# The first block's loads and work in another order, and twelve token tiles instead of fourteen counted ahead of the last block

## The diff under test

- **One queue.** SyncE's queue now carries nearly all loads of block 0. `in_net` is cut in two, with the second weights of the small networks (768 KB of the 1168) moved to its end and loaded after the gathers of `path_tab` have landed; the order behind that point is int_W2, rest of net, LoRA, x of blocks 1 and 2, rest of int_W1, int_W2T, x transposed, rest of the ids. ScalarE issues none of these any more.
- **Block 0.** TensorE does the small networks' first layer straight after the first transpose, and their second layer before the product terms; `lora(0)` comes after `layer2(0)`; six filler matmuls are gone. VectorE centres W2, and builds the shift table, before `products_h(0)`. ScalarE copies xT early, and builds `wx` after the LoRA split.
- **The copy of x to the output** moves from SyncE's queue in the round of expert 1 to ScalarE's, in block 3.
- **The last block.** `EARLY` is 12 token tiles instead of 14, so the tiles counted ahead end with block 5. They are chosen at the start of the last block, counted in the middle of its first layer, and their columns built before the last merge. Four tiles, not two, are left for after the last block. `low_part(n + 3)` follows `rstd_c(b)`.

```diff
-EARLY = TILES - KB
+EARLY = TILES - 2 * KB
@@ SyncE
+            sp.dma_start(net[:, 0:NET_W2], a.net[:, 0:NET_W2]).then_inc(S.net_in, 16)
             sp.dma_start(int_w1, ...).then_inc(S.w1_in, 16)
-            sp.dma_start(net, a.net).then_inc(S.net_in, 16)
             sp.wait_ge(S.path_in0, 16 * KB)
+            sp.wait_ge(S.net_in, 16)
+            sp.dma_start(int_w2v[:, :, 0:D], ...).then_inc(S.int_w2_in, 16)
+            sp.dma_start(net[:, NET_W2:], a.net[:, NET_W2:]).then_inc(S.net_in, 16)
+            sp.dma_start(lora_f, a.lora).then_inc(S.lora_in, 16)
+            sp.dma_start(xt_v[:, KB:3 * KB, :], ...).then_inc(S.x_third, 16)
             sp.dma_start(int_w1x, ...).then_inc(S.w1x_in, 16)
-            sp.dma_start(xt_v[:, KB:3 * KB, :], ...).then_inc(S.x_third, 16)
+            sp.dma_start(int_w2T, ...).then_inc(S.w1x_in, 16)
             sp.dma_start(xT[:, 0:2], xT_v[:, 0:2]).then_inc(S.xT_first, 16)
-            sp.dma_start(int_w2v[:, :, 0:D], ...).then_inc(S.int_w2_in, 16)
-            sp.dma_start(int_w2T, ...).then_inc(S.int_w2_in, 16)
+            sp.dma_start(ids_i[0:ROWS, FIRST_IDS:], ...).then_inc(S.onehot_ids_rest, 16)
...
-            sp.dma_start(xT[:, 2:], xT_v[:, 2:]).then_inc(S.xT_rest, 16)
             for src, parts in ((lora_h, high), (lora_l, low)):
                 ...
+            sp.dma_start(xT[:, 2:], xT_v[:, 2:]).then_inc(S.xT_rest, 16)
+            load_weights(1, (0,))
...
-                if e == 1:
-                    sp.dma_start(out[0:T, :], a.x).then_inc(S.out_in, 16)
-                    sp.dma_start(out[T:T + PAD, :], a.x[0:PAD, :]).then_inc(S.out_in, 16)
@@ GpSimd
+            pool.wait_ge(S.v, 6)
+            pool.tensor_tensor(v_rs, v_ve, ..., ALU.pow).then_inc(S.v_rstd, 1)
             lora_low(0)
             lora_low(1)
             lora_low(2)
-            pool.wait_ge(S.v, 6)
-            pool.tensor_tensor(v_rs, v_ve, ..., ALU.pow).then_inc(S.v_rstd, 1)
+            rstd_h(1)
             lora_low(3)
             gather_path(2)
-            rstd_h(1)
...
-            for m in range(n - 1, n + 3):
+            for m in range(n - 1, n + 2):
                 low_part(m)
             u_low(b - 1)
+            low_part(n + 2)
+            rstd_c(b)
             low_part(n + 3)
-            rstd_c(b)
@@ ScalarE
             xhat(0)
-            act.wait_ge(S.path_in0, 16 * KB)
-            act.dma_start(lora_f, a.lora).then_inc(S.lora_in, 16)
-            act.dma_start(ids_i[0:ROWS, FIRST_IDS:], ...).then_inc(S.onehot_ids_rest, 16)
+            copy_xT(0)
             ... (the shift table is scaled)
-            copy_xT(0)
-            hhat(0)
             ... (silu of the small networks)
+            hhat(0)
             copy_hT(0)
             ... (LoRA scaled)
-            act.wait_ge(S.w1x_in, 16)
-            act.activation(wx, int_w1x[:, 0:DC, :], ...)
             ... (LoRA split, high part)
+            act.wait_ge(S.w1x_in, 32)
+            act.activation(wx, int_w1x[:, 0:DC, :], ...)
...
+                if b == 3:
+                    act.dma_start(out[0:T, :], a.x).then_inc(S.out_in, 16)
+                    act.dma_start(out[T:T + PAD, :], a.x[0:PAD, :]).then_inc(S.out_in, 16)
@@ VectorE, block 0
             shift_h(0)
+            networks_mix()
+            center_w2()
             keep_shift()
-            networks_mix()
+            split_shift()
+            networks_add()
             products_h(0)
+            split_rest(slice(SHIFT, NTAB), 1, NKIND + 1)
+            networks_center()
             dve.wait_ge(S.x_third, 16)
             stats_x(1, 3)
-            networks_add()
             moments_x(1, 3)
+            networks_variance()
             ... (the two additions into wx)
-            networks_center()
             shift_x(1, 3, 2)
-            center_w2()
-            networks_variance()
+            networks_scale()
             scale_h(1)
-            networks_scale()
-            split_shift()
             stats_h(1)
             moments_h(1)
+            shift_h(1)
             dve.wait_ge(S.x_rest, 16)
             stats_x(3, 5)
-            shift_h(1)
             products_x(1)
@@ VectorE, last block
+            choose(early, b - 1, 1)
             merge(n)
             ...
             find_experts(b - 1)
-            choose(early, b, 1)
             scale_c(b - 1)
+            finish_u(b - 1)
             merge(n + 2)
-            finish_u(b - 1)
+            positions(early, 1)
+            columns(0, early)
+            columns(1, early)
             merge(n + 3)
-            positions(early, 1)
-            columns(0, early)
             raw_logits(b)
-            columns(1, early)
             logits(b)
...
-            columns(1, late)
             ...
+            columns(1, late)
@@ TensorE
             transpose_x(0)
+            networks_layer1()
             ...
             shifts()
             transpose_h(0)
-            networks_layer1()
+            networks_layer2()
             gains_h(0)
             pe.wait_ge(S.shift_f, 1)
-            product_terms(0, 0, networks_layer2)
-            networks_sum(mlp_v, 16, 3)
-            product_terms(0, 1)
-            networks_sum(mlp_sq, 24, 5)
+            product_terms(0, 0, lambda: networks_sum(mlp_v, 16, 3))
+            product_terms(0, 1, lambda: networks_sum(mlp_sq, 24, 5))
...
             gate_weights()
-            keep_busy(ps_hT, 6)
             networks_bias()
             ...
-            lora(0)
             transpose_h(1)
             layer2(0)
+            lora(0)
...
                 if not last:
                     transpose_x(b + 1)
+                else:
+                    count_before(0, EARLY, 1)
                 layer1(b, 1, lambda: lora(n + 2))
...
                 else:
-                    count_before(0, EARLY, 1)
                     layer2(b)
```

More of the change, by code:

```diff
@@ L75 @@
 NET_INT, NET_W1 = NET_B1 + 3 * DC, NET_B1 + 4 * DC
-NET_W2 = NET_W1 + 3 * D
-NET_ROWS = NET_W2 + 3 * DC * D
-NET = NET_ROWS + 3 * 3 * DC
+NET_ROWS = NET_W1 + 3 * D
+NET_W2 = NET_ROWS + 3 * 3 * DC
+NET = NET_W2 + 3 * DC * D
 ds = bass.ds
@@ L191, in build @@
         int_b1 = net[:, NET_INT:NET_W1]
-        mlp_w1 = net[:, NET_W1:NET_W2].rearrange("p (k n) -> p k n", k=3)
+        mlp_w1 = net[:, NET_W1:NET_ROWS].rearrange("p (k n) -> p k n", k=3)
         mlp_b2, mlp_g, mlp_be = (net[:, NET_ROWS + n * 3 * DC:NET_ROWS + (n + 1) * 3 * DC]
                                  for n in range(3))
-        mlp_w2 = net[:, NET_W2:NET_ROWS].rearrange("p (k c n) -> p k c n", k=3, c=DC)
+        mlp_w2 = net[:, NET_W2:NET].rearrange("p (k c n) -> p k c n", k=3, c=DC)
         shift_Z = wl[:, NET:NET + DC * NKIND * ROWS].rearrange("p (c k r) -> p c k r", c=DC, k=NKIND)
@@ L331, in _ @@
             sp.dma_start(xt_v[:, 0:KB, :], x_v[:, 0:KB, :]).then_inc(S.x_first, 16)
+            sp.dma_start(net[:, 0:NET_W2], a.net[:, 0:NET_W2]).then_inc(S.net_in, 16)
             sp.dma_start(int_w1, a.int_W1[:, 0:3 * DC * D].rearrange("p (c n) -> p c n", n=D)).then_inc(S.w1_in, 16)
-            sp.dma_start(net, a.net).then_inc(S.net_in, 16)
             sp.wait_ge(S.path_in0, 16 * KB)
+            sp.wait_ge(S.net_in, 16)
+            sp.dma_start(int_w2v[:, :, 0:D], a.int_W2.rearrange("p (c n) -> p c n", c=DC)).then_inc(S.int_w2_in, 16)
+            sp.dma_start(net[:, NET_W2:], a.net[:, NET_W2:]).then_inc(S.net_in, 16)
+            sp.dma_start(lora_f, a.lora).then_inc(S.lora_in, 16)
+            sp.dma_start(xt_v[:, KB:3 * KB, :], x_v[:, KB:3 * KB, :]).then_inc(S.x_third, 16)
             sp.dma_start(int_w1x, a.int_W1[:, 3 * DC * D:].rearrange("p (c n) -> p c n", n=D)).then_inc(S.w1x_in, 16)
-            sp.dma_start(xt_v[:, KB:3 * KB, :], x_v[:, KB:3 * KB, :]).then_inc(S.x_third, 16)
+            sp.dma_start(int_w2T, a.int_W2T.rearrange("p (c n) -> p c n", c=DC)).then_inc(S.w1x_in, 16)
             sp.dma_start(xT[:, 0:2], xT_v[:, 0:2]).then_inc(S.xT_first, 16)
-            sp.dma_start(int_w2v[:, :, 0:D], a.int_W2.rearrange("p (c n) -> p c n", c=DC)).then_inc(S.int_w2_in, 16)
-            sp.dma_start(int_w2T, a.int_W2T.rearrange("p (c n) -> p c n", c=DC)).then_inc(S.int_w2_in, 16)
+            sp.dma_start(ids_i[0:ROWS, FIRST_IDS:], a.onehot_ids[:, FIRST_IDS:]).then_inc(S.onehot_ids_rest, 16)
             def load_weights(e, parts):
@@ L385, in _ @@
                     store_rows(e - 2)
-                load_weights(e, (0,))
+                if e > 1:
+                    load_weights(e, (0,))
                 load_lora(e, slice(0, LK13), 4)
@@ L527, in _ @@
             rstd_x(1, 3)
+            pool.wait_ge(S.v, 6)
+            pool.tensor_tensor(v_rs, v_ve, minus_half[:, 0:3 * NBATCH], ALU.pow).then_inc(S.v_rstd, 1)
             lora_low(0)
@@ L530, in _ @@
             lora_low(2)
-            pool.wait_ge(S.v, 6)
-            pool.tensor_tensor(v_rs, v_ve, minus_half[:, 0:3 * NBATCH], ALU.pow).then_inc(S.v_rstd, 1)
+            rstd_h(1)
             lora_low(3)
             gather_path(2)
```

(29 more changed lines are left out.)

## The program it belongs to

```python
h = _ln(_ln(x, pw_g[pathway_ids], pw_b[pathway_ids]), cp_g[c_ids], cp_b[c_ids])
t = _ln(x, tm_g[time_steps], tm_b[time_steps])
s = _ln(x, ms_g[scale_type], ms_b[scale_type])
m, n, r = (x + _mlp_ln(state, W1, b1, W2, b2, g, be) for three per-batch states)
w = softmax(aw)
cat = concatenate([w[0]*h, w[1]*t, w[2]*m, w[3]*n, w[4]*r, w[5]*s])
u = _ln(silu(cat @ int_W1 + int_b1) @ int_W2 + int_b2, int_g, int_be)
# mixture: 8 experts, 2 per token, hidden size 512, LoRA of rank 16 on all three weights
scores = softmax(u @ Wg.T); expert_weights, expert_indices = top_k(scores, 2)
y_e = lora_out(silu(lora_in(u, W1, b1, A1, B1)) * lora_in(u, W3, b3, A3, B3), W2, b2, A2, B2)
out = x + sum over the two chosen experts of gate * y_e
```

## Where the time went without the edit

| what | value |
|---|---|
| time, three runs | 346.47 us median, 345.89 to 351.97 |
| the profiled execution | 348.37 us, its span 346.6 us |
| busy over the span | PE 91%, DVE 71%, POOL 62%, ACT 43% |
| loaded or stored in the first two slices (8.66 us each) | 198 and 332 GB/s |
| PE busy in tenths, 40 slices | `6599979799999999985999999999999999999950` |
| granted TensorE clock in tenths, 40 slices | `9988859789999999996879999999999999999995` |
| `in_net`, the small networks' constants | 1168 KB, 13.3 us from issue to landing |
| `in_lora` | 1152 KB, 7.7 us |
| `in_shiftZ` | 288 KB, 13.5 us |

### Profiler output for the unedited kernel

How to read it: one execution, slowest core, us unless ns; L and a number is a source line. 1 busy time by engine, 2 the same in 40 slices (tenths; PEclk the granted TensorE clock), 3 DMA queues, 4 the chain that set the end, 5 groups by cost and what they waited for, 6 DMA issues and landing times.

```text
span 346.6 us, 6405 instructions
## 1 busy us (share of the span) xinstructions
PE 315.0 (91%) x1718; PEld 199.2 (57%) x1718; DVE 247.7 (71%) x570; ACT 150.2 (43%) x300; POOL 213.4 (62%) x218
## 2 busy tenths in 40 slices
PE   6599979799999999985999999999999999999950
PEld 3278846466666666652744555665556655565540
DVE  2637948766786877698658987888787767856840
ACT  1365054437657556350034544544444254533440
POOL 3616665958789776665261466887664658648461
PEclk9988859789999999996879999999999999999995
DMA  7999584988466554894157799999999999998952
GB/s 198 332 361 346 185 302 153 387 296 277 149 210 202 175 134 142 346 387 176 48 135 124 132 106 217 158 185 195 167 164 145 154 147 159 209 131 130 155 77 30
DMA packets 80874, 66.92 MB, mean 193 GB/s; under 512 B 64009, under 2 KB 72217, under 8 KB 79897
## 3 DMA queue, kind: packets, MB, share of 16 engines
q1 hardware_dynamic: 71160, 49.32, 56.1%
q0 software_dynamic: 8768, 14.42, 23.5%
q10 hardware_dynamic: 912, 2.77, 2.4%
HBM read 42.35 MB, written 12.12 MB: 157 GB/s over the span
## 4 chain that ended last, share of the span: by engine, by line
PE 35%; DMA 25%; issue 10%; DVE 10%; POOL 8%; POOLq 5%; ACT 5%; DVEq 0%; ACTq 0%
DMA out_rows<-region 21%; PE bank L1403 10%; PE pair L1430 6%; POOLq L582 4%; PE bank L1394 3%; POOL region L576 3%; DMA region<-in_path_tab,region 3%; PE bank L1382 2%; PE bank L1329 2%; POOL out_rows L595 2%; DVE region L1273 1%; PE bank L1358 1%; PE pair L1594 1%; PE bank L1498 1%; DVE region L900 1%
## 5 line engine op out<-in xcount | busy, mean ns | idle before, releaser
L1612 PE MATMUL bank<-w_hi,region 128*128 x312 | 99.8, 382 | 1.1 <-DMA region<-region 1.1
L595 POOL DMA_INDIRECT out_rows<-region x39 | 63.4, 1625 | 46.3 <-ACT region L778 30.8
L1612 PE MATMUL bank<-w_lo,region 128*128 x156 | 59.6, 382 | 0.0
L576 POOL DMA_INDIRECT region<-u_rows,region x39 | 41.2, 1056 | 24.3 <-issue 15.9
L491 POOL TENSOR_TENSOR w_lo<-region,w_hi 128x512 f16<-128x512 f32 x42 | 47.9, 1142 | 12.2 <-ACT w_hi L643 12.0
L1612 PEld LDWEIGHTS bank<-w_hi,region 128*128 128x128 f16 x312 | 30.8, 99 | 35.6 <-issue 3.5
L1403 PE MATMUL bank<-region 128*128 128x256 f32 x192 | 49.6, 396 | 0.0
L643 ACT CAST w_hi<-region 128x512 f16<-128x512 f32 x48 | 29.7, 620 | 32.0 <-DVE region L900 32.0
L768 ACT CAST region<-region 128x512 f16<-128x512 f32 x39 | 24.1, 618 | 38.2 <-DVE region L1273 30.3
L1403 PEld LDWEIGHTS bank<-region 128*128 128x128 f32 x192 | 35.1, 196 | 8.5 <-issue 3.1
L900 DVE SCALAR_TENSOR_TENSOR region<-region,bank 128x512 f32<-128x512 f32 x42 | 28.7, 682 | 12.8 <-PE bank L1387 8.9
(11 more groups left out here) (213 smaller groups left out, 511.7 us busy)
## 6 DMA issues: line engine op xcount, KB each, us to landing
region<-in_W1T SPq DMA_DIRECT2D x8, 512.0 KB, 3.7
region<-in_W3T SPq DMA_DIRECT2D x8, 512.0 KB, 4.5
region<-in_W2T SPq DMA_DIRECT2D x8, 512.0 KB, 4.5
region<-in_biases SPq DMA_DIRECT2D x3, 1280.0 KB, 9.1
u_rows<-region SPq DMA_DIRECT2D x8, 256.0 KB, 4.0
region<-in_int_W SPq DMA_DIRECT2D x2, 768.0 KB, 7.7
region<-in_xT SPq DMA_DIRECT2D x1, 1536.0 KB, 9.9
region<-in_x_tok SPq DMA_DIRECT2D x1, 1280.0 KB, 6.3
```

The costliest lines, as they stand in the source:

```text
L576: pool.indirect_dma_start(rows_in[i % RB], None, u_rows, bass.IndirectOffsetOnAxis(ap=slot_rows[:, 0, i:i + 1], axis=0)).then_inc((S.rows0 ...
L595: pool.indirect_dma_start(out, bass.IndirectOffsetOnAxis(ap=slot_rows[:, 1, i:i + 1], axis=0), gated_rows(i), None, compute_op=ALU.add).th ...
L1612: last = pe.matmul(bank_[:, :], rowsT[q][:, (part_ + c) * P:(part_ + c + 1) * P], w_[:, ds(at + (w + c * H), H)], start=(n == 0), stop=(n ...
```

## Measured

The kernel now needs 2.8% more time.

The changed kernel took 357.98 us (median of 6 runs, 354.49 to 359.29) against 347.85 us for the kernel before (6 runs): a ratio of 1.0278, with a 95% interval of 1.0228 to 1.0329. It is slower. The profiled execution took 356.1 us, its span 354.4 us. Medians in this document are over all runs; ratios leave disturbed runs out, so the two can differ by up to about one per cent.

The account below looks back on a forecast made before the run. TensorE was taken as 90% busy or more from block 1 to the conditioning's end and in the expert stage, leaving gains only in block 0 or sorting: 346.5 - 5 - 3 = 338.5 us, range 333.5 to 344.0.

Parts of the forecast that it names:

- the strongest way to slower: One queue delays LoRA, wx, x's statistics; block 1 waits; block 3's copy delays weights: 354 us; slower by over 2%: 0.04.
- Block 0: minus 5 us: Head of the kernel: layer2(0) about 5.5 us earlier, less a 0.5 us wait on wx; full blocks behind shift too.
- 2.5 us was forecast for both: Block 0: holding back 768 KB of net lets path_tab gathers and shift table land about 2.5 us sooner.
- 5.5 us was forecast: Block 0: layer2(0), at 47.17 us before, should start about 5.5 us earlier.
- The 0.5 us counted for a wait of VectorE on `wx`: Block 0: wx needs W1's rest and W2T, loaded behind LoRA; VectorE waits ahead of shift_x(1, 3), plus 0.5 us.
- Sorting: minus 3 us: Last block into sorting: shorter rstd chain and TensorE's count moved, against merge and late tiles, together minus 3 us.
- The main term: Sorting: with one-hot columns built earlier, the last block's rstd chain on GpSimd shrinks by about 3.3 us.
- The 0.9 us for TensorE's count: Sorting: TensorE's count, about 0.9 us, leaves the way to layer2.
- the merge and the two more late tiles: Sorting, counted against the gain: merge now following the columns, 0.7 us, and four late tiles instead of two, 0.5 us.

## Looking back

### Why the prediction was wrong

The prediction was 338.5 us, faster than 347.85 us, and the kernel took 357.98 us.

**The main cause.** The change moves the copy of x into the output (3.15 MB, DRAM to DRAM) from SyncE's queue, behind the loads of expert 1, to ScalarE's queue in block 3. There it runs beside the loads of expert 3, as packets of 49 KB against less than 2 KB; in 9 us the copy moved 3.15 MB and the loads 0.21 MB. The read of the next LoRA factors, 144 KB, took 10.7 us instead of 2.4 us, TensorE stood 4.75 us and then ran at a granted clock of 0.50, the lower of its two levels. With the copy alone put back the kernel took 348.34 us, 1.0001 times the kernel before; with the copy alone moved in the kernel before, 357.3 us, 1.0236 times. With the copy left in place but cut into 1 KB rows the stall was 0.98 us. With the copy back on SyncE's queue, but in the round of expert 3, block 3 didn't stall and block 4 did, by 3.78 us (352.65 us, 1.0183 times the kernel before): the time between the copy and the next awaited read counts too. The Trainium skill says in "DMA: Bandwidth & Descriptors", section "Queues, rings and completion order", that each DMA engine goes round the queues that have work for it and switches only at the end of a packet. The two traces agree: same queue, same place, same bytes, and in the 9 us that begin 0.9 us after the copy's issue the loads got 0.21 MB beside large packets and 0.66 MB beside small ones. That the turns are strictly one packet each isn't shown.

**The step that failed: the copy and the late loads stood in the sum at zero.** The prediction named them only as the strongest way to slower, with 4 us at each place, and gave slower by over 2% a chance of 0.04; the danger was seen, and no row was read to price it. In the trace of the changed kernel the copy cost 6.9 us, counted from block 2's `layer2` to block 4's (34.23 us against 27.36 us of two undisturbed blocks; 4.75 us of it standing, the rest mostly low clock); in the two other kernels with the copy at this place and in large packets it cost 7.3 and 8.3 us. Putting it back was worth 2.8% of the time, some 9.7 us with an interval of about 2 us either way; whether a part of that lies outside this stretch isn't shown. The two loads of 2 MB, put behind the stores of the LoRA factors and ahead of their read, made that read take 8.0 us instead of 4.5 us; putting them back was worth 1.1% beside either place of the copy. The three parts make up the whole: 2.8% for the copy, 1.1% for the loads, and minus 1.1% for the rest of the change give the measured 2.8%.

**Block 0: minus 5 us was forecast, and all blocks behind it were to shift by as much.** The mechanism was partly right: the gathers landed 1.4 us sooner and the shift table 2.1 us, where 2.5 us was forecast for both, the shift product's wait of 3.10 us went, and the first `layer2` began 3.55 us sooner in the trace, where 5.5 us was forecast (over all eight traces it began at 41.80 to 44.25 us with the new order and at 47.17 and 49.72 us with the old, so this size isn't settled). The 0.5 us counted for a wait of VectorE on `wx` wasn't seen; VectorE stood 2.39 us instead for TensorE's sum of the small networks, whose variance step the change puts ahead of the additions into `wx`. And the shift did not follow: that the full blocks move with block 0 is the second step that failed. Block 1 needs the LoRA factors of expert 1, which are split, stored to DRAM and read back, and that round trip had 1.7 us of slack in the kernel before: the read was issued at 59.63 us and landed 4.5 us later, and the product that uses it began at 65.85 us, when VectorE's merge let it. TensorE was already waiting there in the kernel before, for 2.32 us. Even with the copy and both loads put back, TensorE stood 5.03 us for this read, which landed 1.0 us later than in the kernel before, and the `layer2` of block 1 came only 0.6 us sooner. So the term of minus 5 us was worth about minus 0.6 us in that trace.

LoRA came third on the queue, and its high halves were ready sooner: their first copy was issued at 25.69 us instead of 29.42 us. GpSimd made nothing of it. Its timeline in the kernel after, then in the kernel before:

```profile
28.13 0.20 POOL L473 TENSOR_TENSOR region<-region 128x4 f32<-128x4 f32 x1 [10.14 <-DVE region L813]
...
30.68 1.76 POOL L532 TENSOR_TENSOR region<-region 128x6 f32<-128x6 f32 x1 [1.27 <-DVE region L937]
32.41 3.75 POOL L527 TENSOR_TENSOR w_hi<-w_lo,w_hi 128x576 f16<-128x576 f32 x3
38.66 0.19 POOL L473 TENSOR_TENSOR region<-region 128x2 f32<-128x2 f32 x1 [2.50 <-DVE region L838]
...
39.59 1.27 POOL L527 TENSOR_TENSOR w_hi<-w_lo,w_hi 128x576 f16<-128x576 f32 x1
```

```profile
31.02 3.74 POOL L524 TENSOR_TENSOR w_hi<-w_lo,w_hi 128x576 f16<-128x576 f32 x3
35.93 1.70 POOL L532 TENSOR_TENSOR region<-region 128x6 f32<-128x6 f32 x1 [1.17 <-DVE region L932]
37.61 1.27 POOL L524 TENSOR_TENSOR w_hi<-w_lo,w_hi 128x576 f16<-128x576 f32 x1
```

It stood 10.14 us for VectorE's statistics of x, as it had before (9.45 us). Then the change itself put two waits ahead of the low halves: 1.27 us for the small networks' variance ahead of the first, which used to stand before the fourth only, and 2.50 us for the statistics of h ahead of the fourth, which used to come behind it. The low halves ended at 40.86 us instead of 38.88 us, and the stores behind them began at 42.71 us instead of 41.35 us. The round trip that sets the end of block 1 began later, not sooner; with the copy and both loads put back the stores began at 41.52 us, no sooner either. That an earlier place for the low halves, ahead of these two steps, would free block 1 is argued from this; it wasn't tried.

**Sorting: minus 3 us was forecast and minus 2.1 us measured.** The main term was right. The last rstd (the reciprocal standard deviation, a power on GpSimd), which had run beside VectorE's one-hot columns, took 0.86 + 0.69 us instead of 1.81 + 2.43 us: 2.7 us of the 3.3 us forecast. The Trainium skill says in "GPSIMD Engine Reference", section "1. Specifications", that GpSimd shares its SBUF interfaces with VectorE and contends with VectorE instructions in a two-port mode or with two SBUF inputs. The trace agrees, as the same power took 2.43 us beside the columns, which are a VectorE instruction with two SBUF inputs, and 0.69 us without them. The 0.9 us for TensorE's count was an error: the count left the place before `layer2` for one inside `layer1` of the same block, still on TensorE's path, and the last block took 13.10 us instead of 12.91 us from the `layer2` before to its own. Against that, the merge and the two more late tiles, counted with 1.2 us, came to about 0.6 us, the 2.7 us less the 2.1 us.

The end-to-end figures agree with this within their interval: with the copy and the two loads put back, the rest of the change was worth 1.1%, about 3.8 us (2.3 to 5.4 us), against 0.6 + 2.1 = 2.7 us from the traces.

### What to carry to other kernels

A large DRAM-to-DRAM copy isn't free just because nobody waits for it. In these runs it did no harm where the next small load that is waited for came 10.4 us later on the same queue, about the copy's own length, and harm where that load came 7.6 us later on the same queue or 5.1 us later on another. If it has to go beside urgent loads, cutting its runs short shrank the stall. Before a gain at the head is carried through to the end, look for the round trip that runs beside it, and compare its landing with its use; here a round trip with 1.7 us of slack let only 0.6 us through, with the copy and the two loads put back. When several loads are reordered, follow each one to the engine that has to touch it next, as an earlier landing brings nothing when that engine stands for something else.

### What the runs showed of the hardware that was not expected

Two queues did not share the DMA engines by bytes: a contiguous copy in packets of 49 KB left the other queue 7% of the engines' time and 0.21 MB in 9 us, and the same copy in 1 KB packets, in the same 9 us counted from its issue, left it 20.7% and 0.66 MB, while the copy's own engine time rose only from about 9.0 to 9.9 us. And the stall cost more than its length: where TensorE had stood for 4.75 us, `layer2`'s first products took 2.13 us at a granted clock of 0.50, against 1.16 us at 1.00 where it hadn't.
